# A branch turned round, a copy moved ahead and one Newton step fewer, in a two-layer Perceiver kernel

## What was changed

On PE, ACT and DVE the condition of the branch is turned round, and all that follows the branch in the program stands in a function `rest()`, which is written out once in each arm. SP's branch stays as it was. In the last batch `take_sums` for the first half comes right after `add_out`, ahead of the statistics of the LayerNorm, and `take_heads` comes ahead of `shift_of`. `inverse_root` does three Newton steps in place of four; it runs once for the first three batches and once for the last one.

```diff
 # ACT; SLOW_UNITS is 192, NG * NU is 256
-                act.wait_ge(safe_ready, 1)
-                is_safe = act.value_load(safe)
-                with act.If(is_safe < 1):
-                    with act.Fori(0, B) as b:
...
-            for u in range(NG * NU):
-                quad = u // 2
-                if u == SLOW_UNITS:
-                    slow_exps()
...
+            for u in range(SLOW_UNITS):
+                exp_unit(u)
+            def rest():
+                for u in range(SLOW_UNITS, NG * NU):
+                    exp_unit(u)
...
+            act.wait_ge(safe_ready, 1)
+            is_safe = act.value_load(safe)
+            with act.If(is_safe > 0):
+                rest()
+            with act.Else():
+                slow_exps()
+                rest()
 # DVE
-            is_safe = dve.value_load(safe)
-            with dve.If(is_safe < 1):
+            def slow_vector():
...
-                for _ in range(4):
+                    for _ in range(3):
                         dve.wait_ge(e_own, own)
                         nc.vector.scalar_tensor_tensor(half, rs, -0.5, rs, ALU.mult, ALU.mult).then_inc(e_own, 1)
...
                 add_out(0, 0)
+                take_sums(2 * B - 2)
                 stats_of(1, res1, GROUP[0], 1e-12)
                 scale_of(1, res1, attn1, GROUP[0])
-            shift_of(1, attn1, GROUP[0], 3, attn1_ready)
-            take_sums(2 * B - 2)
                 take_heads(2 * B - 2)
+                shift_of(1, attn1, GROUP[0], 3, attn1_ready)
...
+            dve.wait_ge(safe_ready, 1)
+            is_safe = dve.value_load(safe)
+            with dve.If(is_safe > 0):
+                rest()
+            with dve.Else():
+                slow_vector()
+                rest()
 # PE
-            for quad in range(NG * QUADS):
-                for u in (2 * quad + NBUF, 2 * quad + NBUF + 1):
-                    if u == SLOW_UNITS:
-                        slow_heads()
...
+            fork = (SLOW_UNITS - NBUF) // 2
+            for quad in range(fork):
+                score_unit(2 * quad + NBUF)
+                score_unit(2 * quad + NBUF + 1)
+                finish_quad(quad)
+            score_unit(2 * fork + NBUF)
+            def rest():
+                score_unit(2 * fork + NBUF + 1)
+                finish_quad(fork)
...
+            pe.wait_ge(safe_ready, 1)
+            is_safe = pe.value_load(safe)
+            with pe.If(is_safe > 0):
+                rest()
+            with pe.Else():
+                slow_heads()
+                rest()
```

More of the change, by code:

```diff
@@ L809, in slow_exps @@
             def slow_exps():
-                act.wait_ge(safe_ready, 1)
-                is_safe = act.value_load(safe)
-                with act.If(is_safe < 1):
-                    with act.Fori(0, B) as b:
[L815 to L820, removed]
+                with act.Fori(0, B) as b:
+                    for h in range(HH):
+                        act.wait_ge(slow_step, b * (8 * HH) + (8 * h + 4))
+                        nc.scalar.activation(e_slow, ps[:, 0:4, :].rearrange("p k c -> p (k c)"), ACT.Exp,
+                                             bias=slow_max, scale=SCALE1).then_inc(slow_step, 1)
+                        act.wait_ge(slow_step, b * (8 * HH) + (8 * h + 6))
+                        nc.scalar.copy(et_slow, ps[:, 0:4, :].rearrange("p k c -> p (k c)")).then_inc(slow_step, 1)
             def elu_exp(b):
@@ L863, in _ @@
                         gelu_first()
[L865 to L911, removed]
+            for u in range(SLOW_UNITS):
[3 more added lines that the diff above has]
+                    exp_unit(u)
+                def silu_tanh(m):
+                    rows = P if m < EC else NS * I1
+                    act.wait_ge(gu_mm, m + 1)
+                    if m >= 2:
+                        act.wait_ge(hid_step, m - 1)
+                    nc.scalar.activation(silu[m % 2][0:rows, COLS[0]], ps[0:rows, 3 * (m % 2), COLS[0]], ACT.Tanh, scale=0.5)\
+                      .then_inc(silu_ready, 1)
+                gate1_exps(0)
+                silu_tanh(0)
+                act.wait_ge(e_xn_mm, 4)
+                nc.scalar.copy(xn_t[:, COLS[1]], ps[:, SIDE_BANK, 0:S]).then_inc(e_xn_t, 1)
+                silu_tanh(1)
+                elu_exp(B - 1)
+                act.wait_ge(g1_trans, 1)
+                nc.scalar.copy(gate1_t[:, COLS[0]], ps[0:3 * E1, 6, COLS[0]]).then_inc(g1_ready, 1)
+                nc.scalar.activation(tiny, minus_half[:, 0:1], ACT.Gelu)
+                silu_tanh(2)
+                silu_tanh(3)
+                act.wait_ge(lin_pe, PER_GROUP + AT_LC)
+                nc.scalar.copy(lin_t[:, COLS[1]], ps[:, SIDE_BANK, 2 * S:3 * S]).then_inc(lc_ready, 1)
+                silu_tanh(4)
+                act.wait_ge(lin_pe, PER_GROUP + AT_A1)
+                nc.scalar.copy(attn1_t[:, COLS[1]], ps[:, SIDE_BANK, 0:S]).then_inc(a1_ready, 1)
+                silu_tanh(5)
+                act.wait_ge(f1_mm, FC + 1)
+                for k in range(FC):
+                    ge = nc.scalar.activation(h1_t[:, k, COLS[1]], ps[:, SIDE_BANK, k * S:(k + 1) * S], ACT.Gelu,
+                                              bias=b1_cols[:, BR0 + k:BR0 + k + 1])
+                ge.then_inc(f1_ready, 1)
+                silu_tanh(6)
+                silu_tanh(7)
+                silu_tanh(8)
+                nc.scalar.activation(tiny, minus_half[:, 0:1], ACT.Exp)
+                act.wait_ge(xm_trans, 2)
+                nc.scalar.copy(xn_t[:, COLS[1]], ps[:, SIDE_BANK, 0:S]).then_inc(xm_t, 1)
+                gate1_exps(1)
+                act.wait_ge(gu_mm, EC + 2)
+                nc.scalar.activation(silu[0][0:NS * I1, 0:S], ps[0:NS * I1, SIDE_BANK, 0:S], ACT.Silu).then_inc(silu_ready, 1)
+                act.wait_ge(gu_mm, EC + 3)
+                nc.scalar.activation(silu[1], ps[:, 3, :], ACT.Silu).then_inc(silu_ready, 1)
+                act.wait_ge(g1_trans, 2)
+                nc.scalar.copy(gate1_t[:, COLS[1]], ps[0:3 * E1, 2, 0:S]).then_inc(g1_ready, 1)
+                act.wait_ge(gu_mm, EC + 4)
+                act.wait_ge(hid_step, EC + 2)
+                nc.scalar.activation(silu[0], ps[:, 0, :], ACT.Silu).then_inc(silu_ready, 1)
@@ L1321, in norm_of @@
[L1321 to L1333, removed]
-                    own += 1
@@ new lines, in rest @@
+                dve.wait_ge(e_own, own)
+                nc.vector.tensor_scalar_mul(of_eight, of_eight, DH1 ** -0.5).then_inc(e_own, 1)
+                own += 1
+                take_heads(2 * B - 3)
+                dve.wait_ge(folded, SG * (B - 1))
+                combine(B - 2, y_diff[:, B - 2, :], comb_step, 3 * (B - 2))
+                side_out(e_xn_mm, 1, xn_t[:, 0:2 * S], e_xn_t, slice(0, 2 * S))
+                select(B - 2)
+                dve.wait_ge(comb_step, 3 * (B - 1) + 1)
@@ new lines, in rest @@
+                add_diff(slice(2, 3), 2)
+                stats_of(0, x, slice(2, 3), 1e-5)
+                dve.wait_ge(lin_loaded, LIN_LOADS)
+                bias_in(0)
+                norm_of(0, slice(2, 3), 2, e_xn)
+                bias_in(1)
+                side_out(e_xn_mm, 2, xn_t[:, 2 * S:3 * S], e_xn_t, slice(0, S))
+                elu_norm(0)
+                bias_in(2)
+                side_out(e_xn_mm, 3, wg_t, wg_ready, slice(0, E1))
+                elu_norm(1)
+                residual(GROUP[0])
@@ new lines, in rest @@
+                elu_norm(2)
+                inverse_root(GROUP[0])
+                side_out(lin_pe, AT_QN, qn_t[:, COLS[0]], qn_ready, COLS[0])
+                diagonals(0, 0)
+                side_out(lin_pe, AT_LC, lin_t[:, COLS[0]], lc_ready, COLS[0])
+                add_out(0, 0)
+                take_sums(2 * B - 2)
+                stats_of(1, res1, GROUP[0], 1e-12)
+                scale_of(1, res1, attn1, GROUP[0])
+                take_heads(2 * B - 2)
+                shift_of(1, attn1, GROUP[0], 3, attn1_ready)
@@ new lines, in rest @@
+                side_out(lin_pe, AT_A1, attn1_t[:, COLS[0]], a1_ready, COLS[0])
+                f2_residual(0)
+                gelu_in(0)
+                gelu_in(1)
+                gelu_in(2)
+                gelu_in(3)
+                for i in range(3):
+                    rows = slice(E1 * i, E1 * (i + 1))
+                    sp1 = nc.vector.tensor_copy(spread[rows, :].rearrange("p (e i) -> p e i", i=I1),
+                                                ident[rows, rows].unsqueeze(2).to_broadcast([E1, E1, I1]))
@@ new lines, in rest @@
+                sp1.then_inc(spread1, 1)
+                for b in range(FIRST):
+                    add_f2(slice(b, b + 1), b + 1)
+                stats_of(2, f2_sum, GROUP[0], 1e-12)
+                scale_of(2, f2_sum, res1, GROUP[0])
+                shift_own(2, res1, GROUP[0], 4)
+                add_lin(GROUP[0])
+                stats_of(3, x, GROUP[0], 1e-5)
+                take_sums(NG - 1)
+                norm_of(3, GROUP[0], 5, xm_ready)
```

(265 more changed lines are left out.)

653 lines of the change are left out of this document (234 added, 419 removed).

## What the kernel has to compute

```python
x = x + xattn0(layernorm(x), ctx, mask)          # single-head attention over 2048 context rows
x = x + attn0(layernorm(x))                      # 16 heads
x = x + ffn0(layernorm(x))                       # 8 experts, top 2
# fourth block: differential attention, 32 half-heads of 4 features
q = (layernorm(x) @ Wq.T).reshape(b, t, 32, 4);  k = (ctx @ Wk.T).reshape(b, n, 32, 4)
att = softmax(q @ k.T * 0.5);  att = att[:, :, 0] - lam * att[:, :, 1];  x = x + att @ v
# fifth block: linear attention
q, k, v = heads(h @ Wq + bq), heads(h @ Wk + bk), heads(h @ Wv + bv)     # h = layernorm(x)
qn = elu(q) / norm(elu(q));  kn = elu(k) / norm(elu(k))
c = qn @ (kn.T @ v) / sqrt(8)
a = layernorm(c @ Wo + bo + h) * g1 + be1
x = x + layernorm(gelu(a @ W1 + b1) @ W2 + b2 + a) * g2 + be2
x = x + moe1(layernorm(x))                       # 32 experts, top 8, and two shared ones
```

## Baseline

| | before |
|---|---|
| time, median of 3 runs | 538.46 us (534.07 to 539.28) |
| time of the profiled execution | 532.51 us |
| its span | 530.7 us |
| busy: PE, ACT, DVE | 463.7 us (87%), 346.5 us (65%), 225.1 us (42%) |
| chain that ended last | PE 62%, DVE 17%, ACT 9%, issue 5%, DMA 3% |
| mean granted clock of PE | 0.968 |

### One profiled run, no edit

How to read it: one execution, slowest core, us unless ns; L and a number is a source line. 1 busy time by engine, 2 the same in 40 slices (tenths; PEclk the granted TensorE clock), 3 DMA queues, 4 the chain that set the end, 5 groups by cost and what they waited for, 6 DMA issues and landing times.

```text
span 530.7 us, 9211 instructions
## 1 busy us (share of the span) xinstructions
PE 463.7 (87%) x3687; PEld 243.8 (46%) x3687; DVE 225.1 (42%) x651; ACT 346.5 (65%) x548; POOL 55.0 (10%) x82
## 2 busy tenths in 40 slices
PE   6888987898998699998999989999769979685787
PEld 4566765545687434442444424434213223233465
DVE  2425416248787522136232212332314732257874
ACT  3447355245753298889988899888939957852232
POOL 5226234100400000000000000000000000010000
PEclk9999999999989999999999999999969989797899
DMA  6887293888000084505205052050492000000000
GB/s 221 226 199 243 103 385 143 272 226 176 2 2 1 7 187 102 120 1 133 48 1 120 1 123 58 1 120 2 106 156 51 2 0 1 1 0 1 1 0 21
DMA packets 37385, 47.29 MB, mean 89 GB/s; under 512 B 12252, under 2 KB 28376, under 8 KB 36696
## 3 DMA queue, kind: packets, MB, share of 16 engines
q1 hardware_dynamic: 37336, 46.62, 33.5%
HBM read 32.19 MB, written 14.42 MB: 88 GB/s over the span
## 4 chain that ended last, share of the span: by engine, by line
PE 62%; DVE 17%; ACT 9%; issue 5%; DMA 3%; SPq 2%; POOL 1%; DVEq 0%; ACTq 0%
PE ps L2218 19%; PE ps L2200 10%; ACT k_parts L849 4%; PE ps L1893 4%; PE ps L1918 3%; PE ps L1760 3%; PE ps L1743 2%; DMA wide<-in_ctx 2%; ACT work L726 2%; DVE max L940 2%; PE ps L2295 2%; PE ps L2241 2%; DVE x_res L1079 1%; PE ps L1800 1%; PE ps L1804 1%
## 5 line engine op out<-in xcount | busy, mean ns | idle before, releaser
L849 ACT ACTIVATE k_parts<-ps 128x1024 f32<-128x1024 f32 x256 | 242.7, 1049 | 43.0 <-PE ps L2200 42.7
L2218 PE MATMUL ps<-k_parts,v 128*32 128x512 f32 x1024 | 142.3, 621 | 10.1 <-DVE weights L1193 7.1
L2200 PE MATMUL ps<-wide,work 48*128 48x256 bf16 x1024 | 82.9, 277 | 12.4 <-ACT k_parts L849 5.3
L2200 PEld LDWEIGHTS ps<-wide,work 48*128 48x128 bf16 x1024 | 38.2, 95 | 70.4 <-ACT k_parts L849 45.8
L2218 PEld LDWEIGHTS ps<-k_parts,v 128*32 128x32 f32 x1024 | 20.6, 109 | 41.0 <-issue 28.0
L1061 DVE TENSOR_SCALAR wide<-ps,b_cols 128x128 f32<-128x128 f32 x64 | 18.0, 344 | 38.5 <-PE ps L1893 38.4
L486 POOL TENSOR_TENSOR rstd<-var_eps,minus_half 128x1 f32<-128x1 f32 x8 | 4.3, 542 | 219.8 <-DVE var_eps L476 219.8
L1893 PEld LDWEIGHTS ps<-xn_t,k_parts 128*128 128x128 f32 x128 | 16.6, 192 | 21.9 <-issue 12.7
L769 ACT ACTIVATE k_parts<-ps,nmax 128x128 f32<-128x128 f32 x64 | 22.6, 389 | 3.8 <-DVE nmax L1006 3.8
L1733 PEld LDWEIGHTS ps<-small_w,wide 128*128 128x128 f32 x128 | 16.3, 191 | 15.8 <-ACT v L719 12.4
L1733 PE MATMUL ps<-small_w,wide 128*128 128x128 f32 x128 | 17.5, 279 | 6.4 <-ACT v L719 6.4
(11 more groups left out here) (288 smaller groups left out, 643.7 us busy)
## 6 DMA issues: line engine op xcount, KB each, us to landing
key_rep<-k_parts SPq DMA_DIRECT2D x24, 512.0 KB, 6.5
work<-key_rep SPq DMA_DIRECT2D x64, 192.0 KB, 5.1
work<-in_mask_BxS_ik SPq DMA_DIRECT2D x4, 1024.0 KB, 7.1
wide<-key_rep SPq DMA_DIRECT2D x1, 2048.0 KB, 13.1
q_rep<-weights SPq DMA_DIRECT2D x24, 64.0 KB, 2.0
wide<-q_rep SPq DMA_DIRECT2D x6, 192.0 KB, 3.7
wide<-in_ctx SPq DMA_DIRECT2D x4, 256.0 KB, 3.6
k_parts<-in_L_ffn_w SPq DMA_DIRECT2D x1, 1024.0 KB, 5.5
```

The costliest lines, as they stand in the source:

```text
L849: nc.scalar.activation(probs_d[:, at:at + 2 * BANK], ps[:, bank:bank + 2, :].rearrange("p k c -> p (k c)"), ACT.Exp, scale=SCALE1).then_in ...
L2200: mm = nc.tensor.matmul(ps[:, 2 * (u % NBUF) + half, i * QW:(i + 1) * QW], key_ring[rows, g, c * P:(c + 1) * P], q_rows[b % 2][rows, g * Q ...
L2218: mm = nc.tensor.matmul(ps[32 * i:32 * (i + 1), SUM_BANK, :].rearrange("p (h c) -> p h c", h=2), v1[:, at_v:at_v + 32], probs[:, :, i % 2, :],
```

## Timing with the edit

Change in run time: -2.8%.

The kernel after takes 520.99 us (median of 4 runs, 519.93 to 523.43). The kernel before, run beside it, takes 536.46 us (median of 4 runs, 534.07 to 539.28). The ratio of the runs is 0.9716, with a 95% interval of 0.9645 to 0.9787: 15.5 us less by the medians, 11 to 19 us by the interval. The execution of after that was profiled took 523.43 us, its span 519.8 us. It is the slowest of its four, and the profiled execution of before was faster than all four beside it, so the two traces lie only 9.1 us apart. They have to be compared by stretches.

What follows compares the result with a forecast made beforehand. ACT's exponentials were taken to set the pace up to the branch, where PE stalls. Terms 8 + 3.0 + 0.9 + 0.7 - 1.5 = 11 us, off 538.5 us, gave 527.5 us, range 522 to 534 us.

Steps and rivals of the forecast that it cites:

- 10.4 us lost at the branch: PE's quads at the branch take 16.1 us where the pace gives 5.6 us; 8 us go, 2.5 us remain.
- The copy moved ahead: Last batch: copy of the sums starts at 430.49 in place of 433.53 us, while PE waits for it; gain 3.0 us.
- LayerNorm's own end: Last batch: LayerNorm ends 0.7 us later, but PE has a fold and two quads to do first.
- One Newton step less: Three operations 0.29 us apart go while PE waits for the queries; gain 0.9 us.
- 0.7 us in the last batch: One Newton step less there saves three operations 0.23 us apart; gain 0.7 us.
- the jump at the end: Taken jump moves to the end of each engine's program, where it may outlast the last store; cost 1.5 us.
- The strongest way to no gain: At the branch the flag's load makes the stall; end jump costs another 4.4 us; about 538 us; within-1% chance 0.13.

Runs made afterwards that it cites:

- the short jump: The kernel before with the slow paths of PE, ACT and DVE cut to one head of 32, the jump still taken: 524.65 us, ratio 0.9773.
- the two changes on DVE alone: The kernel before with three Newton steps and `take_sums` and `take_heads` moved as in the change, the branch as before: 529.64 us, ratio 0.9833.

## Looking back

### Why the prediction was wrong

The main cause of the gain is the long taken jump on PE. Turning PE's branch alone shortens the stretch around it, from the matmul of the score bound to the first matmul of the fold behind the branch, from 21.3 to 11.6 us; keeping the jump but cutting the slow path under it to one head of 32 does the same (11.6 us). The jump stalls because the code behind it has to be fetched: with the long jump PE stood 4.4 to 4.8 us and again 2.3 to 3.6 us, and went on each time 2.8 to 3.4 us after a packet of code had started to come in. Its matmuls then ran at the lower of the clock's two levels, 1.2 GHz (granted clock 0.50 from 386.5 to 395.9 us in the kernel before; without the stall it is 1.00 over the stretch). The Trainium skill, "Runtime: NRT & Kernel Launch", section "Instruction fetch mechanics", says that a taken branch whose target lies outside the two pages at hand forces a DMA fetch of the target's page before the engine can go on, and that fetching ahead is purely sequential. The traces agree: at the short jump, just as taken, DVE stood 0.13 us longer than when it fell through (0.85 against 0.72 us), at the long one 5.2 us.

The prediction forecast 527.5 us (522 to 534) and a gain of 11 us; 520.99 us and 15.5 us were measured. That the long jump stalls and that PE waits for the late copy was right. The steps that failed are the two largest terms of the sum: the branch was put 1.8 us too low, as the load of the flag was priced and costs nothing, and the copy 1.4 us too low, as the lower clock behind a long wait was put at nothing. Step by step:

- **8 of the 10.4 us lost at the branch would go, 2.5 us would remain for the wait and the load of the flag.** Mis-sized: 9.8 us went, and 0.6 us remained. The load costs nothing visible: ACT ran 24 exponentials across it in 22.3 us without a gap, and with load and branch taken out the stretch stayed at 11.6 us. The 1.1 us that PE still stands is a wait for the transfer of the last batch's queries, and it is 1.25 us with load and branch taken out.
- **The copy moved ahead gives 3.0 us.** Mis-sized: the stretch from `add_out` to the Gelu of the first three batches became 4.45 us shorter, because the wait took more than itself. The wait gave the 3.0 us (3.86 us before, 0.83 us after). The other 1.4 us are the clock: behind the 3.86 us PE ran at the lower level (granted clock 0.50) from 434.2 to 437.0 us, and behind the 0.83 us the clock stays at 1.00.
- **LayerNorm's own end comes 0.7 us later and costs nothing.** It came 2.4 us later (6.1 us after the start of `add_out`, 3.7 us before), as DVE, with `take_heads` ahead of `shift_of`, stands 1.79 us for PE's fold first. That it costs nothing held, but by a small margin: it ends at 428.61 us, and PE takes the result at 428.95 us without a wait.
- **One Newton step less gives 0.9 us in the first three batches.** It gave 0.4 us: from the fold behind the branch to `add_out` it is 30.1 us in both kernels that have three steps, against 30.5 us. The wait was misjudged: PE had waited only 0.38 us for those queries, and the rest of the saving is idle time of DVE.
- **And 0.7 us in the last batch.** Right on PE: from the gate matmuls ahead of the norms (L2295 before, L2327 after) to the first transpose of the queries, it was 5.73 us (491.90 to 497.63) and is 5.06 us (480.79 to 485.85).
- **1.5 us for the jump at the end.** It is 2.7 us in the traces: 0.9 us inside the span and 1.8 us behind it. With PE's branch alone turned round the time was also 3.9 us above the span (527.24 against 523.3 us; 1.8 us before), so PE's jump alone is enough for it.
- **The strongest way to no gain, the load making the stall**, did not happen; the short jump, which loads the flag just the same, excludes it.

With measured terms the sum is 9.8 + 4.45 + 0.4 + 0.7 - 2.7, about 12.7 us, inside the interval of 11 to 19 us. Of the 6.5 us between forecast and result, 1.7 us are these terms. Another 2.0 us are the base: the sum was taken from 538.46 us, the median of three runs, and 11 us less than 536.46 us would have been 525.5 us. The last 2.8 us stay open. Part of it may be the branch, as the stretch around it took 22.3 and 22.6 us in two other traces with the long jump. Part may be the copy: the two changes on DVE alone gained 9.0 us by the runs, against 4.9 us by stretches. The mean granted clock of the kernel before was 0.946 to 0.967 in the 29 executions of it that were timed for the experiments, and 0.968 in the one on which the terms rest; for the kernel after it was 0.963 to 0.973. Where the clock was lost in those executions was not traced.

### What to carry to other kernels

In this kernel a runtime branch cost by how far it jumped on the engine that sets the pace, and not by the test: lay the program out so that the usual case runs straight on, or keep the code that is jumped over short. With two arms the arm not taken still has to be jumped over at the end, which cost 2.7 us here; the short jump had nothing to pay there (the time was 1.8 us above the span, as before). A wait of some 4 us on TensorE should be priced at more than its length, as the matmuls behind it ran at the lower clock: 3.0 us less of waiting gave 4.45 us.

### What the runs showed of the hardware

- A long jump stalls twice on PE, in all three traces that have it: 4.39 to 4.81 us ahead of its first instruction, then 2.26 to 3.55 us in the middle of a weighing, after only six matmuls. Each stall ends 2.8 to 3.4 us after a packet of 16 KB of code has started. DVE's jump over 32 heads cost 5.2 us, ACT's over 32 heads, two operations each, nothing that the trace shows.
- Behind a wait of 3.86 us for the copy PE ran at a granted clock of 0.50; the stretch took 22.35 to 22.47 us in four traces (mean clock 0.92). In a fifth, of an execution of 541.04 us, it took 26.66 us (mean clock 0.74) behind the same wait.
